# The expert units' weighted products in two halves, and a third pair of first-layer banks in the last turn

## The diff under test

Unit `u`'s product becomes two VectorE instructions, `c{u}` for bank 0 and `c{u}_` for bank 1, with semaphores of their own: `l2_ps0` and `c_ok0` for bank 0, `l2_ps` and `c_ok` for bank 1. The second layer of the next unit waits bank by bank. In the last turn (DRAIN2) the first layer takes three pairs of banks in turn, the third being `mp`, which the mixes no longer use. The label lists FILL1, FILL2, MERGED, DRAIN1 and DRAIN2 are new. The diff, with all of the lists but the beginning of MERGED and of DRAIN2 left out:

```diff
-MERGED = """l0 e0 l1 e1 w0 q1 l2 cb1 l3 e2 r2 r2_ e3 l4 e4 l5 xl out e5 rr w1 z l6 l7 n5 e6 f0 st0 f0_ g0 e7 l8 xb y0 y0_ fz
-sm0 e8 f1 l9 s0 c0 e9 ap0 l10 f1_ l11 y1 y1_ g1 e10 f2 e11 c1 l12 l13 f2_ e12 e13 l14 g2 w2 l15 e14 y2 e15 w3
...
+MERGED = """l0 l1 e0 q1 l2 e1 cb1 e2 l3 w0 r2 e3 r2_ rr l4 l5 out e4 e5 f0 l6 z e6 l7 f0_ l8 e7 xl y0 y0_ st0 g0 f1 e8 c0 l9
+l10 e9 c0_ f1_ g1 l11 w1 y1 y1_ c1 f2 xb c1_ e10 e11 l12 l13 e12 f2_ e13 g2 l14 w2 w3 l15 e14 sm0 y2 ap0 s0 y2_
...
-DRAIN2 = """l0 l1 q1 e0 e1 cb1 l2 w0 e2 l3 w1 out l4 z e3 l5 xb e4 y0 l6 n5 e5 l7 e6 e7 y0_ c0 l8 w2 l9 y1 e8 l10 e9 e10 l11
...
+DRAIN2 = """w0 l0 e0 l1 l2 q1 e1 l3 e2 cb1 l4 e3 out e4 w1 l5 e5 l6 xb z l7 y0 y0_ e6 c0 l8 l9 e7 e8 e9 l10 e10 c0_ w2 y1 c1
...
         hp = [ctx.enter_context(nc.psum_tensor(f"hp{i}", [P, 2, N], F32)) for i in range(2)]
         rp = ctx.enter_context(nc.psum_tensor("rp", [P, 2, N], F32))
         mp = ctx.enter_context(nc.psum_tensor("mp", [P, 2, N], F32))
+        hidden3 = hp + [mp]
         mseg = mp[:, :, :].rearrange("p k (b t) -> p (k b) t", b=B)
         mflat, oflat = (t[:, :, :].rearrange("p k n -> p (k n)") for t in (mp, rp))
         otok = oflat.rearrange("p (b c) -> p b c", b=B)
@@ -223,7 +226,7 @@
         names = """w_a w_b w_c w_d prep wpre konst x_in st0 sm0 sm1 ap0 t1_ps a_t c_t d1 mix1 k_ps kvr wkv act_wkv
         u_ps f1_ps lif1 d2 mix2 r2_ps er2 fk_ps relu sq kv_ps gate
         f2_ps lif2 t4_ps y_ok xr_in xp_out xb_in pj_ps t_ok t0_ok t1_ok tl0 tl1 ts0_in ts1_in lg_ps route exps
-        wt_ps wt_ok wd_out wb0 wb1 l1_ps g_ok l2_ps c_ok cm_ps cm_ok o_ps fin st5 sm5 ap5 x_out slow"""
+        wt_ps wt_ok wd_out wb0 wb1 l1_ps g_ok l2_ps0 l2_ps c_ok0 c_ok cm_ps cm_ok o_ps fin st5 sm5 ap5 x_out slow"""
         s = {n: sem(n) for n in names.split()}
         block = ctx.enter_context(nc.Block())
 
@@ -571,14 +574,14 @@
                 act.wait_ge(s["wt_ps"], m + 1)
                 sc.copy(wts, mp[:, 1, :]).then_inc(s["wt_ok"], 1)
 
-            def experts(m):
+            def experts(m, last=False):
                 for i in range(TURNS):
                     yield f"e{i}"
                     act.wait_ge(s["l1_ps"], START["l1_ps"] + m * TURNS + i + 1)
                     if i >= GS and i % EG == 0:
                         act.wait_ge(s["l2_ps"], m * UNITS + (i - GS) // EG + 1)
                     e = i % E
-                    sc.activation(g[:, i % GS], hp[i % 2][:, :, :], ACT.Gelu,
+                    sc.activation(g[:, i % GS], (hidden3[i % 3] if last else hp[i % 2])[:, :, :], ACT.Gelu,
                                   bias=b1t[:, e:e + 1]).then_inc(s["g_ok"], 1)
 
             def second(m):
@@ -598,7 +601,7 @@
             with act.Fori(3, NCH) as n:
                 run(MERGED, mix(n), channel(n - 1), experts(n - 2), second(n - 2), tail(n - 3))
             run(DRAIN1, channel(NCH - 1), experts(NCH - 2), second(NCH - 2), tail(NCH - 3))
-            run(DRAIN2, experts(NCH - 1), second(NCH - 1), tail(NCH - 2))
+            run(DRAIN2, experts(NCH - 1, last=True), second(NCH - 1), tail(NCH - 2))
             run(TAIL, tail(NCH - 1))
 
         @block.vector
@@ -974,14 +977,18 @@
                 per = [len(range(i, UNITS, WB)) for i in range(WB)]
                 for u in range(UNITS):
                     yield f"c{u}"
-                    dve.wait_ge(s["l2_ps"], m * UNITS + u + 1)
+                    dve.wait_ge(s["l2_ps0"], m * UNITS + u + 1)
                     i = u % WB
                     uses[i] += 1
                     dve.wait_ge(s[f"wb{i}"], (m * per[i] + uses[i]) * 16 * EG)
                     if u % CW == 0:
                         dve.wait_ge(s["cm_ps"], START["cm_ps"] + m * 2 + u // CW)
                     gg = u % NG
-                    ve.scalar_tensor_tensor(cw[:, u % CW], rp[:, :, :], b2t[:, gg:gg + 1], wbs[:, i],
+                    ve.scalar_tensor_tensor(cw[:, u % CW, 0], rp[:, 0, :], b2t[:, gg:gg + 1], wbs[:, i, 0],
+                                            ALU.add, ALU.mult).then_inc(s["c_ok0"], 1)
+                    yield f"c{u}_"
+                    dve.wait_ge(s["l2_ps"], m * UNITS + u + 1)
+                    ve.scalar_tensor_tensor(cw[:, u % CW, 1], rp[:, 1, :], b2t[:, gg:gg + 1], wbs[:, i, 1],
                                             ALU.add, ALU.mult).then_inc(s["c_ok"], 1)
 
             def tail(m):
@@ -1120,6 +1127,7 @@
 
             def combine(m, c):
 
+                pe.wait_ge(s["c_ok0"], m * UNITS + CW * c + CW)
                 pe.wait_ge(s["c_ok"], m * UNITS + CW * c + CW)
                 for gg in range(NG):
                     for r in range(4):
@@ -1135,10 +1143,16 @@
                         pe.wait_ge(s["ts0_in"], m * HALF_TS + HALF_TS)
                     if i == TURNS // 2:
                         pe.wait_ge(s["ts1_in"], m * HALF_TS + HALF_TS)
-                    pe.wait_ge(s["g_ok"], m * TURNS + i + 1)
+                    if last and i == 2:
+                        pe.wait_ge(s["wt_ok"], m + 1)
+                    elif last and i > 2:
+                        pe.wait_ge(s["g_ok"], m * TURNS + i)
+                    else:
+                        pe.wait_ge(s["g_ok"], m * TURNS + i + 1)
+                    into = hidden3[i % 3] if last else hp[i % 2]
                     q, e = i // E, i % E
                     for h in range(2):
-                        t = te.matmul(hp[i % 2][:, h, :], w1s[:, e, :], ts[:, 2 * q + h, :], start=True, stop=True)
+                        t = te.matmul(into[:, h, :], w1s[:, e, :], ts[:, 2 * q + h, :], start=True, stop=True)
                     t.then_inc(s["l1_ps"], 1)
 
             def second(m):
@@ -1152,15 +1166,17 @@
                             if u == 0:
                                 pe.wait_ge(s["fin"], START["fin"] + m)
                             else:
-                                pe.wait_ge(s["c_ok"], m * UNITS + u)
+                                pe.wait_ge(s["c_ok0"], m * UNITS + u)
                             if u == CW:
                                 pe.wait_ge(s["cm_ok"], m * 2 + 1)
                         else:
                             yield f"y{u}_"
+                            if u:
+                                pe.wait_ge(s["c_ok"], m * UNITS + u)
                         for j in range(EG):
                             t = te.matmul(rp[HD * j:HD * j + HD, i, :], w2[:, EG * gg + j, :],
                                           g[:, (EG * u + j) % GS, i, :], start=True, stop=True)
-                    t.then_inc(s["l2_ps"], 1)
+                        t.then_inc(s["l2_ps" if i else "l2_ps0"], 1)
                     if u == CW - 1:
                         yield "q0"
                         combine(m, 0)
```

More of the change, by code:

```diff
@@ L36 @@
 TAIL = "xb q1 cb1 out z n5 fz st".split()
-MERGED = """l0 e0 l1 e1 w0 q1 l2 cb1 l3 e2 r2 r2_ e3 l4 e4 l5 xl out e5 rr w1 z l6 l7 n5 e6 f0 st0 f0_ g0 e7 l8 xb y0 y0_ fz
-sm0 e8 f1 l9 s0 c0 e9 ap0 l10 f1_ l11 y1 y1_ g1 e10 f2 e11 c1 l12 l13 f2_ e12 e13 l14 g2 w2 l15 e14 y2 e15 w3
-y2_ t1 at st c2 d1 l16 mxk l17 ct y3 y3_ f3 e16 e17 l18 l19 c3 e18 f3_ e19 s1 g3 l20 w4 l21 y4 w5 mxv y4_ k s2
-e20 l22 e21 l23 k_ e22 mxr e23 l24 c4 l25 ke e24 y5 y5_ e25 kv w6 l26 l27 e26 kv1 l28 e27 l29 kv2 e28 s3 e29 l30
@@ L43 @@
[L43 to L47, removed]
@@ L48 @@
-c15 ft ws fl d2 mx2 sp1""".split()
+MERGED = """l0 l1 e0 q1 l2 e1 cb1 e2 l3 w0 r2 e3 r2_ rr l4 l5 out e4 e5 f0 l6 z e6 l7 f0_ l8 e7 xl y0 y0_ st0 g0 f1 e8 c0 l9
+l10 e9 c0_ f1_ g1 l11 w1 y1 y1_ c1 f2 xb c1_ e10 e11 l12 l13 e12 f2_ e13 g2 l14 w2 w3 l15 e14 sm0 y2 ap0 s0 y2_
+t1 e15 at l16 c2 ct l17 y3 c2_ s1 e16 y3_ e17 c3 f3 l18 c3_ l19 f3_ e18 l20 e19 l21 d1 g3 y4 y4_ s2 e20 w4 e21
+mxk k mxv l22 e22 l23 w5 e23 k_ s3 c4 l24 l25 ke mxr y5 e24 c4_ n5 o e25 y5_ fz kv l26 w6 l27 kv1 c5 e26 dl l28
@@ new lines @@
+e27 l29 e28 kv2 e29 l30 kv3 l31 e30 l32 c5_ y6 y6_ e31 e32 st gt w7 v l33 li2 e33 c6 l34 v_ l35 e34 y7 ve c6_ xf
+e35 ap3 ap4 y7_ ex w8 c7 c7_ ft2 fl2 r r_ re q0 l36 ex2 l37 cb0 y8 pq y8_ e36 l38 c8 e37 l39 t4 e38 l40 e39 y9
+c8_ y9_ e40 yt l41 l42 nm pj e41 l43 w9 e42 l44 e43 c9 e44 l45 c9_ w10 y10 l46 w11 y10_ y e45 e46 l47 l48 e47
+e48 l49 e49 c10 pj_ th xs l50 sm1 l51 y11 c10_ tl0 e50 c11 y11_ e51 c11_ tl1 lg l52 w12 l53 y12 e52 e53 ra rb
+l54 e54 c12 u l55 e55 y12_ u_ l56 e56 l57 e57 c12_ y13 l58 e58 l59 w13 y13_ rc e59 l60 e60 l61 sp0 c13 e61 y14
@@ L49 @@
+l62 l63 c13_ e62 e63 w14 y14_ li rd w15 c14 wT c14_ y15 wc ws sp1 y15_ c15 c15_ ft fl d2 mx2""".split()
 FIRST = """xl st0 sm0 ap0 t1 at ct d1 mxk mxv mxr pb0 k k_ ke v v_ ve o dl pb1 ex r r_ re ex2 pq nm y pb2 u u_ li ft sm1 fl
 d2 mx2""".split()
-FILL1 = """r2 xl r2_ st0 sm0 rr f0 f0_ g0 ap0 t1 at ct d1 f1 f1_ g1 f2 f2_ s0 g2 f3 f3_ s1 g3 s2 mxk k k_ ke s3 mxv mxr o
-dl kv kv1 kv2 kv3 gt v xf li2 v_ ap3 ve r ap4 ft2 fl2 ex r_ pq re ex2 t4 yt pj nm xs pj_ th sm1 tl0 tl1 y lg ra
-rb rc u u_ li ft rd fl wT wc sp0 d2 mx2 ws sp1""".split()
@@ L54 @@
[L54 to L68, removed]
@@ L69 @@
```

(36 more changed lines are left out.)

## The computation

```python
x = x + _layernorm(attn(_layernorm(x)))     # time mix, spikes, channel mix, spikes
x = x + _layernorm(ffn(_layernorm(x)))
# in ffn:
h = x @ Wm + bm
t = h.reshape(bs * L_ * H, HD)
w = jax.nn.softmax(t @ expert_emb, axis=-1)
topw, topi = jax.lax.top_k(w, K)            # K = 2
hmid = jax.nn.gelu(jnp.einsum('td,edi->tei', t, W1) + b1, approximate=False)
eo = jnp.einsum('tei,eio->teo', hmid, W2) + b2
comb = (take_along(eo, topi) * topw[:, :, None]).sum(axis=1)
return comb.reshape(bs, L_, d) @ Wo + bo
```

## Where the time went without the edit

| | |
|---|---|
| time, median of 3 runs | 2293.56 us |
| the profiled execution | 2291.39 us, span 2289.6 us |
| granted TensorE clock, mean | 0.982 |
| TensorE busy | 2099.3 us (92%) |
| ScalarE busy | 1515.1 us (66%) |
| VectorE busy | 1448.3 us (63%) |

### Profiler output for the unedited kernel

One profiled execution on the slowest core, in us unless ns is written; L12 is line 12 of the kernel. 1 busy time (PEld: TensorE's weight loads), 2 busy tenths in 40 slices (PEclk: granted clock), 3 DMA queues, 4 the chain that ended last, 5 costly groups with the idle time before them and its releaser, 6 DMA issues. The chain is left out here.

```text
span 2289.6 us, 31300 instructions
## 1 busy us (share of the span) xinstructions
PE 2099.3 (92%) x9824; PEld 938.9 (41%) x9824; DVE 1448.3 (63%) x1956; ACT 1515.1 (66%) x1546; POOL 213.2 (9%) x333
## 2 busy tenths in 40 slices
PE   2568999999999999999999999999899999999997
PEld 1224344344444434444443444444344444444432
DVE  6574765858567585766758575675857667583532
ACT  1116757768676676767668676776867667686775
POOL 2010100001010010101001010100001010010000
PEclk9789999999999999999999999999999999999999
DMA  4013242432424233242423324242342524233442
GB/s 104 10 37 97 65 125 83 112 95 84 132 72 117 82 109 107 76 130 65 133 83 104 112 74 126 69 135 75 94 120 64 142 64 126 81 99 108 120 134 83
DMA packets 119698, 220.26 MB, mean 96 GB/s; under 512 B 34496, under 2 KB 64064, under 8 KB 119616
## 3 DMA queue, kind: packets, MB, share of 16 engines
q1 hardware_dynamic: 119616, 219.42, 33.8%
HBM read 164.79 MB, written 20.97 MB: 81 GB/s over the span
## 5 line engine op out<-in xcount | busy, mean ns | idle before, releaser
L581 ACT ACTIVATE g<-hp,b1t 128x1024 f32<-128x1024 f32 x1024 | 1089.8, 1112 | 491.0 <-PE hp L1141 412.1
L1141 PE MATMUL hp<-ts,w1s 128*128 128x512 f32 x2048 | 738.5, 471 | 26.4 <-ACT g L581 22.9
L1161 PE MATMUL rp<-g,w 128*32 128x512 f32 x4096 | 509.0, 604 | 47.1 <-DVE cw L984 46.2
L984 DVE SCALAR_TENSOR_TENSOR cw<-rp,b2t,wbs 128x1024 f32<-128x1024 f32 x256 | 328.1, 1282 | 324.4 <-PE rp L1161 241.0
L1141 PEld LDWEIGHTS hp<-ts,w1s 128*128 128x128 f32 x2048 | 358.7, 190 | 403.1 <-issue 190.8
L1050 PE MATMUL mp<-s,fwk 128*128 128x512 f32 x512 | 244.1, 605 | 5.9 <-ACT AT L502 2.4
L1090 PE MATMUL mp<-c,fwv 128*128 128x512 f32 x512 | 231.1, 595 | 1.2 <-ACT s L518 1.2
L1161 PEld LDWEIGHTS rp<-g,w 128*32 128x32 f32 x4096 | 102.1, 109 | 287.5 <-issue 224.1
L1050 PEld LDWEIGHTS mp<-s,fwk 128*128 128x128 f32 x512 | 93.7, 191 | 121.3 <-issue 98.1
L1090 PEld LDWEIGHTS mp<-c,fwv 128*128 128x128 f32 x512 | 95.8, 190 | 112.0 <-issue 108.2
L891 DVE COPY c<-last_v 128x8 f32<-128x8 f32 x16 | 2.8, 175 | 200.4 <-PE mp L1090 200.4
(11 more groups left out here) (159 smaller groups left out, 2102.3 us busy)
## 6 DMA issues: line engine op xcount, KB each, us to landing
wbs<-wd SPq DMA_DIRECT2D x1024, 128.0 KB, 2.6
ts<-c SPq DMA_DIRECT2D x512, 64.0 KB, 2.0
xt<-in_L_attn_x SPq DMA_DIRECT2D x16, 512.0 KB, 4.8
c<-in_L_attn_x SPq DMA_DIRECT2D x16, 512.0 KB, 3.9
xps<-c SPq DMA_DIRECT2D x16, 512.0 KB, 3.0
xpf<-xps SPq DMA_DIRECT2D x16, 512.0 KB, 5.4
out<-comb SPq DMA_DIRECT2D x16, 512.0 KB, 3.1
wd<-c SPq DMA_DIRECT2D x16, 256.0 KB, 2.2
```

Source lines behind the costliest of these rows:

```text
L581: sc.activation(g[:, i % GS], hp[i % 2][:, :, :], ACT.Gelu, bias=b1t[:, e:e + 1]).then_inc(s["g_ok"], 1)
L984: ve.scalar_tensor_tensor(cw[:, u % CW], rp[:, :, :], b2t[:, gg:gg + 1], wbs[:, i], ALU.add, ALU.mult).then_inc(s["c_ok"], 1)
L1141: t = te.matmul(hp[i % 2][:, h, :], w1s[:, e, :], ts[:, 2 * q + h, :], start=True, stop=True)
L1161: t = te.matmul(rp[HD * j:HD * j + HD, i, :], w2[:, EG * gg + j, :], g[:, (EG * u + j) % GS, i, :], start=True, stop=True)
```

## Timing with the edit

Change in run time: -2.7%.

| | before | after |
|---|---|---|
| time, median | 2292.36 us | 2230.45 us |
| ratio (95% interval) | | 0.9727 (0.971 to 0.9744) |
| span of the profiled execution | 2289.6 us | 2228.8 us |

The two profiled spans differ by 60.8 us.

A forecast was written before the change was run, and what follows sets the result against it. TensorE was taken to bound the merged turns and ScalarE the last turn; 2293.6 - 25 (halves) + 5 (extra VectorE work) - 7 (third pair) gave about 2267 us, range 2240 to 2298 us.

The forecast's parts named there:

- What bounded the turns: Merged turns: TensorE bounds, busy over nine tenths, with nearly all idle time ahead of the second layer ending at the weighted product.
- The halves' own gain: TensorE's waits for the weighted product: handing over bank by bank removes about half of 51 us, some 25 us.
- The new order of the merged turn: Label order of the merged turns: the prediction gave it no claim and no size.
- The new lists of the fill and the drain: Label orders of the first and last turns: counted as nothing.
- a wait of 1.50 us: TensorE's wait for a product in the merged turns, as much as 1.50 us, where VectorE comes late.
- The VectorE price: VectorE works 0.22 us more for each of 256 units, 56 us in all; some 5 us reaches TensorE.
- The rival that the prediction named: VectorE's chain is full at late products: 56 us lengthen turns by some 30, time about 2315 us; chance of slower 0.15.
- The third pair: Last turn, ScalarE-bound: a third pair of first-layer banks closes gaps after four GELUs, 16 x 0.46 us, about 7 us.

## Looking back

### Why the prediction was right on the bound and wrong on the size

**What bounded the turns: right.** TensorE was said to be the bound of the merged turns and to lose its time at the weighted product. In the thirteen turns its waits there fell from 42.9 to 2.2 us, and the turns became 46.4 us shorter (1756.0 to 1709.6).

**The main cause.** The halves and the new label lists (the orders in which the engines take their steps) together emptied those waits. In the thirteen turns the halves alone in the old lists brought 16.9 us and the new lists alone, with whole products, 17.9 us; the whole change brought 46.4, so that some 11.6 us came only from having both.

**The halves' own gain: about right for the old lists only.** Half of the waiting was to go, some 25 us, and 5 us to come back as VectorE's extra work. With the halves alone in the old lists the waits of the whole execution fell from 51.4 to 22.4 us and the kernel took 2270.2 us, 22 us less than before.

**The new order of the merged turn had no term in the sum: this step failed.** The new lists of the fill and the drain were counted as nothing, and that of the merged turn was left out without a reason, so that half of the waits was taken for all that the turns could gain. With two pairs of first-layer banks throughout, the new lists brought 8.0 us to whole products (2284.4 us) but 26.1 us to halves (2270.2 to 2244.1 us); in the thirteen turns it was 17.9 and 29.1 us. Of the 61.9 us measured 27 were forecast; these 26 us are the main part of what was missing.

A half can start early only if its weights are there and VectorE is free while TensorE fills the other bank. The prediction named a wait of 1.50 us, which stands at the turn's last unit, and took it for VectorE coming late; but VectorE was idle there for 0.94 us, until the routing weights had landed. With the halves alone it stood 1.15 us at that place, and TensorE waited 1.01 us in spite of the halves. In the new lists with whole products VectorE waited for TensorE's second bank instead (0.32 us) and TensorE for the whole product (0.89 us). With both, the first half of the last unit but one started 0.32 us into the filling of its second bank, and the next matmuls followed without a wait. VectorE's waits for weights in the thirteen turns show the same: 14.6 us before, 24.7 with the halves alone, 0.4 with the new lists alone and 0.4 with both.

Of the lists that were counted as nothing, that of the fill brought nothing (261.9 and 261.8 us to the first copy of a chunk's output). Those of the drain cost 8.5 us with halves when there are only two pairs of banks (143.0 and 151.5 us from the fifteenth of the sixteen copies to the end); with three pairs, the old list of the last turn put back changed nothing that the runs can show.

**The VectorE price: too small in what it reaches.** The two lines of products add up to 55 us more (56 was forecast), while VectorE's busy time grew by 41.7 us, as halves that follow each other overlap. The prediction let 5 us of it reach TensorE. With the products cut in two but handed over together, the kernel took 2305.4 us, 18 to 21 us above whole products in the same lists, and TensorE's waits for the product rose by 15 us over nearly the same number of waits (66 instead of 65). The rival that the prediction named, a VectorE chain so full that the halves lengthen the turns by some 30 us, did not come: with the early handover the turns shortened. Whether those 18 to 21 us are a full chain or only the longer product at each wait was not separated.

What the cut costs is read off two rows: 1.28 us for 1024 elements, 0.748 for 512, so 1.04 ns an element and about 0.21 us an instruction; where the second half follows right behind the first, the pair takes 1.41 us, 0.13 us more than the whole. The Trainium skill, page "VectorE: DVE Perf Modes", section "The TRN2 errata", gives VectorE instructions a fixed cost beside their elements. By this trace that is so; the table there has 120 cycles at 0.96 GHz for a PSUM source, 0.125 us by estimate, and the 0.21 us measured here is more.

**The third pair: right in mechanism, its size depends on the list.** It was to close sixteen gaps of 0.46 us, 7 us. From the fifteenth copy to the end ScalarE's idle time ahead of GELUs fell from 16.0 to 8.2 us. Against the old list of the last turn with halves, where the gaps had shrunk to 0.34 to 0.37 us, the pair is worth about 4 us (143.0 to 139.0 us in that stretch, an estimate, as a little of the lists differs there); against the new list with two pairs it is worth 13.7 us (2244.1 to 2230.5), as the new lists are themselves slower there with two pairs. With the old list of the last turn put back and the pair kept the kernel took 2231.0 us, the same as the whole change.

**Not in the sum: the clock.** Four stretches of the old turns ran at the 1.2 GHz level, each right after a wait of 1.78 to 2.14 us, three of them for a product. The trace after shows none in the turns, and TensorE's busy time there is 7.9 us less. It goes with the lists and not with the halves: with the halves alone five stretches fell and the busy time stayed (1685.0 us, before 1684.8), with the new lists alone none did (1678.1 us), and one did with the products cut in two but handed over together. This rests on one profiled execution of each kernel.

**The range.** Its lower end, 2240 us, lies about where all 51 us of waiting and the third pair's 7 us would be gone and 5 us of VectorE's work added: 2293.6 - 51 - 7 + 5, some 2241 us. It left no room for a gain outside the waits, and the clock alone gave some 7 us in the turns.

### What to carry to other kernels

When a producer and a consumer hand a buffer to and fro, cut it where the engines can hold different parts at once, and then look again at the order around it: the early start is worth only what its other inputs (here weights by DMA) and its engine's place in line allow. Price a cut and an order together, two by two; in this kernel the cut without the early handover was a loss of about 20 us in the new lists, and with it a gain of 22 or 40 us, by the order. Look at a stage by itself, too: in the whole time the new lists alone were worth 8 us, as a loss in the drain hid most of the 17.9 us that they brought to the thirteen turns.

A bank is a natural seam for such a handover: in the trace here VectorE read bank 0 from 1224.25 while TensorE wrote bank 1 from 1223.93. The Trainium skill, page "PSUM — Partial Sum Buffer", section "PSUM bank collisions raise a hardware error", asks for semaphores that guard PSUM by bank and group of 32 partitions, by bank in the simple version.

### What the runs showed of the hardware

- TensorE's granted clock fell to half inside an otherwise dense turn, after a wait of 2.08 us: in the 2.80 us ahead TensorE had 0.67 us of work, and the sixteen matmuls behind it took 3.06 us instead of 1.92.

```profile
848.50:851.30 2.80, 0.67 (x6) 0.42 (x4) 1.28 (x1) 1.27 (x2) 0.00 (x0) 1.00 0.81 214
```

- Where the clock fell, a stray wait cost twice, in itself and in the clock behind it. The length of the wait alone does not tell whether it falls: in the same trace a longer wait, and in the trace after one of 2.22 us, were followed by sixteen matmuls in 1.92 us. Before, then after:

```profile
1621.95 1.92 PE L1161 MATMUL rp<-g,w 128*32 128x512 f32 x16 [3.40 <-DVE cw L984]
...
1468.56 1.92 PE L1177 MATMUL rp<-g,w 128*32 128x512 f32 x16 [2.22 <-DVE cw L987]
```

- Two products of 128x512 that follow each other on VectorE take 1.41 us together, less than twice the 0.748 us of one.
- It stays open which single move in the new lists brings the weights and the products of the turn's last units into step; the lists were exchanged only whole, save that of the last turn.
